# A two-attention decoder block: VectorE adds the fourth probability tiles of the first head group, in both layers

### What does this kernel compute?

```python
# x, ctx: (8, 512, 512) f32, 16 heads of 32; one batch element per core
def attn(xq, xkv, Wq, Wk, Wv, Wo, rotary):
    q, k, v = xq @ Wq, xkv @ Wk, xkv @ Wv        # layer 0 adds biases and a rotation of q and k
    s = softmax(q @ k.T / sqrt(32))              # 512 x 512 for each head
    return (s @ v) @ Wo
x = layernorm(x + attn(x, x, ...))               # layer SELF
x = layernorm(x + attn(x, ctx, ...))             # layer CROSS
x = layernorm(x + ffn(x))                        # 512 -> 64 units of 16 -> 512
```

### Which lines change?

For group 0 of both layers VectorE adds the fourth tile to `acc` too, at step 4, ahead of that step's two reductions. `weighted` then returns without a call of `sums` for that group, and `sum_rest` makes the only one, from `acc` alone. The counts that ScalarE and the transfers wait on are adapted. In the layer CROSS GpSimd's first additions of heads 0 and 1 no longer wait for the second half of the query transfers (`q_in[1]`); those of heads 2 and 3 still do.

```diff
+FULL = ((0, 0), (0, 2), (1, 0), (1, 2))
+def all_added(layer, g):
+    return (layer, g) in FULL
+def full_count(layer, g, c):
+    return NC * FULL.index((layer, g)) + c + 1
...
 GpSimd, first additions
-                        if c == 0 and q == NGRP:
-                            for s in q_in[0] + q_in[1]:
+                        if q == NGRP and c == 0:
+                            for s in q_in[0]:
                                 pool.wait_ge(s, 96)
                             pool.wait_ge(q_first_in, 48)
+                        if q == NGRP and c == 2:
+                            for s in q_in[1]:
+                                pool.wait_ge(s, 96)
...
 ScalarE, reuse of a probability tile
-                            if g3 == ALL_ADDED and kt3 == KT - 1:
+                            if all_added(layer, g3) and kt3 == KT - 1:
                                 if c == 0:
                                     act.wait_ge(o_full, q3 + 1)
-                                act.wait_ge(acc_full, NC * layer + c + 1)
+                                act.wait_ge(acc_full, full_count(layer, g3, c))
...
 VectorE, step n, ahead of reduce(layer, s, 0) and reduce(layer, s, 1)
+                    if g == 1 and kt == 0 and all_added(layer, 0):
+                        for c in range(NC):
+                            add_fourth(layer, 0, c)
...
 TensorE, weighted()
                 last.then_inc(o_full, 1)
-                if g == NGRP - 1 or g == ALL_ADDED:
+                if g == NGRP - 1 or all_added(layer, g):
                     return
                 pe.wait_ge(negmax_ready, NGRP * layer + min(g + 2, NGRP))
...
 TensorE, sum_rest()
-                if g == ALL_ADDED:
-                    pe.wait_ge(negmax_ready, NGRP * (layer + 1))
-                    pe.wait_ge(acc_full, NC * (layer + 1))
+                if all_added(layer, g):
+                    pe.wait_ge(negmax_ready, NGRP * layer + min(g + 2, NGRP))
+                    pe.wait_ge(acc_full, full_count(layer, g, NC - 1))
                     return sums(acc, True, True)
```

More of the change, by code:

```diff
@@ L87, in dve_count, with added @@
     return layer * sum(heads) + sum(heads[:g]) + c - pool_heads(g) + 1
+def all_added(layer, g):
+    return (layer, g) in FULL
+def full_count(layer, g, c):
+    return NC * FULL.index((layer, g)) + c + 1
 def used_count(layer, n):
-    return layer * (STEPS - 2) + n + 1 - (n >= KT * ALL_ADDED + KT - 1)
+    def added(which, last):
+        return len([g for g in range(NGRP) if all_added(which, g) and KT * g + KT - 1 <= last])
+    past = STEPS - 1 - added(SELF, STEPS) if layer else 0
+    return past + n + 1 - added(layer, n)
 def small_count(layer, t):
```

### Where does the old version spend its time?

One profiled execution on the slowest core, in us unless ns is written; L12 is line 12 of the kernel. 1 busy time (PEld: TensorE's weight loads), 2 busy tenths in 40 slices (PEclk: granted clock), 3 DMA queues, 4 the chain that ended last, 5 costly groups with the idle time before them and its releaser, 6 DMA issues.

```text
span 241.4 us, 3601 instructions; the slowest of 8 cores (240.2 to 241.4 us)
## 1 busy us (share of the span) xinstructions
PE 231.9 (96%) x1190; PEld 145.7 (60%) x1190; DVE 183.8 (76%) x259; ACT 146.7 (61%) x271; POOL 144.6 (60%) x155
## 2 busy tenths in 40 slices
PE   7999999999999989999999999999999999999990
PEld 7788878755354445447788887644544444468850
DVE  2589988978679989986671478958589898857954
ACT  4556632176689787861963351488577677715762
POOL 2089995049198961969891065039598905908544
PEclk9999999999999999999999999999999999999998
DMA  6999899373981040579158289672000000000004
GB/s 150 305 324 296 189 204 208 69 169 68 223 257 49 0 177 3 174 194 272 61 120 194 66 196 206 160 164 74 3 3 2 1 5 0 0 3 3 0 0 174
DMA packets 12196, 28.76 MB, mean 119 GB/s; under 512 B 4370, under 2 KB 4626, under 8 KB 11282
## 3 DMA queue, kind: packets, MB, share of 16 engines
q1 hardware_dynamic: 12178, 28.54, 44.7%
HBM read 14.70 MB, written 1.05 MB: 65 GB/s over the span
## 4 chain that ended last, share of the span: by engine, by line
PE 76%; SPq 7%; DMA 5%; DVE 5%; ACT 3%; issue 1%; POOL 1%; POOLq 0%; DVEq 0%; ACTq 0%
PE g L1451 15%; PE g L1282 15%; PE o_acc L1365 12%; PE x L1339 10%; PE x L1417 7%; PE g L1319 6%; PE s_acc L1381 5%; SPq L356 4%; DMA prob<-xT 3%; DMA q_stack<-neg_rows 3%; PE x L1566 1%; PE x L1583 1%; DVE o_lo L1030 1%; SPq L330 1%; PE x L1440 1%
## 5 line engine op out<-in xcount | busy, mean ns | idle before, releaser
L968 DVE TENSOR_REDUCE neg_max<-x 128x2 f32<-128x1024 f32 x64 | 75.6, 1214 | 16.3 <-PE x L1339 16.3
L749 ACT ACTIVATE prob<-g 128x512 f32<-128x512 f32 x112 | 60.8, 595 | 22.8 <-PE g L1451 22.2
L1451 PE MATMUL g<-q_stack,k_stack 98*128 98x512 f32 x128 | 46.6, 436 | 1.3 <-DMA q_stack<-neg_rows 1.2
L1451 PEld LDWEIGHTS g<-q_stack,k_stack 98*128 98x128 f32 x128 | 21.6, 187 | 35.6 <-ACT prob L749 23.1
L1339 PE MATMUL x<-k_stack,q_stack 96*128 96x512 f32 x128 | 38.6, 403 | 0.0
L527 POOL TENSOR_TENSOR acc<-res,prob 128x512 f32<-128x512 f32 x16 | 21.9, 1400 | 23.1 <-PE s_acc L1381 12.6
L527 POOL TENSOR_TENSOR acc<-prob 128x512 f32<-128x512 f32 x16 | 21.1, 1348 | 24.1 <-DMA q_stack<-prob 12.4
L1365 PE MATMUL o_acc<-prob,values 128*32 128x512 f32 x224 | 29.8, 604 | 0.0
L1339 PEld LDWEIGHTS x<-k_stack,q_stack 96*128 96x128 f32 x128 | 23.2, 189 | 7.0 <-DVE neg_max L968 2.1
L1282 PE MATMUL g<-x_hi,w_hi 128*128 128x512 f32 x48 | 19.4, 404 | 0.1
L1282 PE MATMUL g<-x_lo,w_hi 128*128 128x512 f32 x48 | 18.9, 395 | 0.0
(11 more groups left out here) (189 smaller groups left out, 445.3 us busy)
## 6 DMA issues: line engine op xcount, KB each, us to landing
k_stack<-prob SPq DMA_DIRECT2D x42, 128.0 KB, 2.4
q_stack<-o_hi SPq DMA_DIRECT2D x16, 128.0 KB, 2.4
q_stack<-acc SPq DMA_DIRECT2D x14, 128.0 KB, 2.4
prob<-xT SPq DMA_DIRECT2D x4, 256.0 KB, 5.8
prob<-a_wq SPq DMA_DIRECT2D x4, 256.0 KB, 8.3
acc<-rotary SPq DMA_DIRECT2D x2, 512.0 KB, 8.0
res<-rotary SPq DMA_DIRECT2D x2, 512.0 KB, 10.6
raw<-a_wv SPq DMA_DIRECT2D x1, 1024.0 KB, 12.3
```

Of the source, the lines that this page charges most:

```text
L749: act.activation(p_tile(layer, n)[:, c], G[i % NG][:, :], ACT.Exp, scale=SCALE).then_inc(g_evac, 1)
L968: dve.reduce_max(neg_max[:, a % 2, col:col + 2], X[n % NX][:, :].rearrange("p (t k) -> p t k", t=2), AX.X, negate=True).then_inc(x_done, 1)
L1451: pe.matmul(g_bank(("score", layer, n, c))[:, :], k_stack[0:98, slot, P * kt:P * kt + P], q_stack[0:98, slot, :], start=True, stop=True).t ...
```

### What were the times without the change?

| | |
|---|---|
| time, median of 3 | 244.7 us (244.24 to 245.08) |
| profiled execution: its own time | 243.17 us |
| its span, slowest core | 241.4 us (others 240.2 to 241.3) |
| granted TensorE clock | 0.993 to 0.999 |
| TensorE busy | 231.9 us, 96% |
| VectorE busy | 183.8 us, 76% |
| ScalarE busy | 146.7 us, 61% |
| GpSimd busy | 144.6 us, 60% |
| share of the chain that ended last | TensorE 76%, VectorE 5%, GpSimd 1% |

### What did the forecast say?

TensorE was taken to bound both attention stages. Dropping one call of sums per layer saves 1.5 us, less 0.4 us for catching up: 1.1 us saved, 243.6 us, range 242.6 to 244.9.

### What happened to the run time?

The kernel now needs 0.65% less time.

| | before | changed |
|---|---|---|
| time, median of 13 | 244.39 us | 242.67 us |
| ratio | | 0.9935, 95% interval 0.9908 to 0.9963 |
| spans of the cores, profiled execution | 240.2 to 241.4 us | 238.1 to 240.4 us |

A forecast was written before the change was run, and what follows sets the result against it.

The forecast's parts named there:

- The call's price, 0.75 us: TensorE, both attention layers: a step ending in a call of sums takes 3.96 us, a plain one 3.21; 1.5 us saved.
- VectorE's 2.48 us of additions fit where it idled: First layer, step 4, ahead of the reductions: four additions fit from 62.03 to 64.51; the next reduction starts 1.5 us late.
- 0.2 us off in each layer for the catching up: Steps 4 and 5: VectorE catches up, but step 5's second score pair waits a few tenths for a buffer; 0.2 us per layer.
- GpSimd's earlier start in the second layer: Starting about 2.5 us sooner, GpSimd's thirds end near 168.4, not 170.8; VectorE's additions end at 171.0, about when sums is due.
- The strongest way to the other side: Both layers: late reductions hold back scores and turning of maxima beyond a step's slack, 1.2 us each; 245.6 us; slower 0.13.

### Why the prediction held, and which term of it was mis-sized

**The main cause.** The kernel is faster because TensorE, which is busy 96% of the time and sets the pace of the attention steps, makes one call of sums less in each layer. Steps are counted within a layer from 0, and each is timed from its weighted products (a probability tile times the values) to the next step's. The time from the weighted products of step 3 to those of step 4 fell from 3.96 to 3.20 us in the first layer and to 3.19 in the second (medians of 8 cores). Measured to step 6's products, where the late work of VectorE has been made up, the gain is 0.76 and 0.77 us, 1.5 us in all; the time of the whole kernel fell by 1.6 us (0.9 to 2.2). With the call put back and everything else of the change left in place, the ratio to the kernel before was 1.000 (0.9967 to 1.0032) and every one of these steps was back at its old length. So neither the busier VectorE nor the earlier release of GpSimd's buffers gave anything by itself.

**The call's price, 0.75 us: right.** It was read as the difference of a step with a call (3.96) and one without (3.21), not as the 1.04 us that the call's own row shows, which overlaps its neighbours. Measured: 0.76 and 0.77.

**VectorE's 2.48 us of additions fit where it idled: right, and just.** Before, VectorE waited 1.7 us for scores there. Forecast for the first layer were additions from 62.03 to 64.51 and reductions 1.5 us late; measured were 61.83 to 64.32 and reductions that began 1.5 us after their scores.

**0.2 us off in each layer for the catching up: the mis-sized term.** The prediction took this off because reductions that start 1.5 us late make a score pair of the next step wait for its buffer. It measured 0.0. The scores of step 5 did wait for their buffer, but that cost 0.06 us (4.02 against 3.96), and the next step was 0.06 us shorter (3.33 against 3.39). With the additions cut to one column, which takes 2.1 us of VectorE's work away, the stretch from step 3's to step 6's products was 10.54 and 10.68 us against 10.55 and 10.67. An engine that waits in every step has slack, which a delay must use up before it shows; here all of 1.5 us were absorbed. The forecast of 1.1 us saved was 0.4 us short by this term; the last 0.1 us to the measured 1.6 lies within the interval, as the forecast does. The time itself, 242.67 us, lies at the low edge of the stated range (242.6 to 244.9). Of the 0.9 us below the forecast 243.6, 0.3 us are the kernel before, taken as 244.7 us (median of 3) and measured as 244.39 (median of 13).

**GpSimd's earlier start in the second layer: right in time, not priced.** The prediction had its third additions end near 168.4, just as VectorE came free; they ended at 167.95, and VectorE began at 168.09. What it left open is how much hung on that. Without the earlier start the second layer's stretch from step 3's to step 6's products was 12.68 us instead of 10.67, and the kernel slower than before (1.0066, 1.0035 to 1.0096). Waiting for data explains little of this, because VectorE adds head by head. On one core GpSimd's last sum was there at 169.78, so that additions held up by nothing else would have ended near 170.5 (an estimate, 169.78 plus one addition of 0.68), just when the call of sums was due (0.88 us behind the weighted products at 169.57). The same estimate gives 0.0 to 0.25 us of delay on the eight cores, where TensorE waited 1.64 to 1.88. What came on top was that VectorE's first addition, begun at 167.48 with its operands ready, lasted 2.85 us instead of 0.68 while GpSimd was still adding; the other three came only then, to 172.1. TensorE stood still for 1.64 us before its call of sums on this core. The earlier start alone, in the kernel before, changed nothing (1.0007, 0.9974 to 1.0039): it is a condition of the gain, not a gain.

That two such instructions lengthen each other where they overlap shows at a second place, which is in the kernel before as well as in the changed one: a VectorE addition that began 0.85 us into a GpSimd addition took 0.98 us instead of 0.68, and the GpSimd instruction that met it next 1.74 us instead of 1.28.

By the Trainium skill, SBUF — State Buffer, section "Who interferes with whom", a VectorE instruction with two inputs in SBUF contends with a GpSimd instruction that reads SBUF. By the same page of the Trainium skill, section "SBUF: two separate sides", whichever of the two starts first gets the shared ports for its whole instruction while the other is blocked fully. The trace agrees that they contend: 2.77 to 2.92 us on all 8 cores where the two met, 0.68 to 0.69 where GpSimd had finished. At the second place VectorE got in at about the end of the one GpSimd addition, as the page has it; in the kernel without the earlier start it was kept out past the end of one GpSimd addition and through the next, and there the measurement decides. Why the two places differ stays open. No run took the overlap away while leaving the dependence on GpSimd, so the share of each in the 2.0 us is estimated and not measured apart.

**The strongest way to the other side, 245.6 us by late reductions: it did not come, but it lies close behind this change.** The prediction's condition was that the late reductions cost more than a step's slack, 1.2 us in each layer. With a second pass of 2.5 us behind the additions, each layer's stretch from step 3's to step 6's products grew by 3.4 to 3.6 us and the ratio to the kernel before was 1.022. That loss took mainly another path: TensorE waited 2.1 us for `acc` before its call of sums. The first pass is free; the second cost 2.4 us on cores that kept their clock (1.4 in one layer of one core) and up to 4.7 us in that step where TensorE's granted clock fell to half behind the wait, as it did on five of the eight cores in each layer. The loss that lay closest was the one just told: about 2 us of GpSimd's lateness in the second layer alone turned the gain into a loss of 1.6 us.

### What carries over to other kernels?

Price work that is taken off the bottleneck by the difference of two otherwise equal steps, and check that the difference survives a few steps on, where the borrowed slack has been paid back. Work given to an engine in its idle time is free only up to the point where the next engine waits for its result; one pass was free here and a second of the same size cost about its own length, and more on the cores whose clock fell. Before VectorE gets an operation with two SBUF inputs, look at what GpSimd does at that moment: start GpSimd's part earlier (which is what was run here) or put VectorE's after it (which was not), even where GpSimd's start, taken alone, looks irrelevant.

### What did the runs show of the hardware that was not expected?

- A VectorE addition of 128x512 from two SBUF tiles was held for about 2.2 us through GpSimd's back-to-back additions. It was issued during one of them, at 167.48, and wasn't let in at the boundary to the next (about 168.5) but only when the last had ended at 169.78. GpSimd's four additions kept their pace, 5.01 us. Behind a single GpSimd addition, at the other place told above, the hold was 0.3 us and ended about with it.
- Reductions of VectorE from PSUM under the same GpSimd additions were not held (2.36 us for two, from 165.21, as elsewhere).
- With the additions passed twice, TensorE was busy for only about 1 us of 65 to 68 in the first layer, with one wait of 2.06 to 2.10 us. It then continued at half its clock (0.50, 1.2 GHz) on five cores, on one of them through all of 68 to 74, and at the full clock on three, in the same kernel at the same place: 6.45 us for the step on one core, 7.84 on the next. Without GpSimd's earlier start one core of eight fell likewise in the second layer, after a wait of 1.81 us, while others with waits of up to 1.88 us kept theirs.
- In the kernel before and the changed one, the step of the first layer that waits for the transfer of the row maxima (from step 10's to step 11's weighted products) varies between cores from 3.1 to 4.1 us before and from 3.1 to 4.5 us after. It hides up to a microsecond of the first layer's gain on a single core, which is why stretches ahead of it were compared over all cores.
